# Written-out batch loops and result-counted PSUM banks in three attention stages of an audio tower

**Trace summary.** How to read it: one execution, slowest core, us unless ns; L and a number is a source line. 1 busy time by engine, 2 the same in 40 slices (tenths; PEclk the granted TensorE clock), 3 DMA queues, 4 the chain that set the end, 5 groups by cost and what they waited for, 6 DMA issues and landing times. The chain is left out here.

```text
span 1796.3 us, 30452 instructions
## 1 busy us (share of the span) xinstructions
PE 1454.0 (81%) x10126; PEld 1103.1 (61%) x10126; DVE 1129.3 (63%) x2512; ACT 696.2 (39%) x1429; POOL 284.8 (16%) x217
## 2 busy tenths in 40 slices
PE   4577877889888888887698999688487978889676
PEld 3566775566565555654587888677465646657435
DVE  5666655756765775783464443557576766767596
ACT  1122230544443544354354553343123423233385
POOL 1111113012013003100000003651312220200000
PEclk8678896989888888989799999889798989899987
DMA  4000035043135026130712333320546252231001
GB/s 131 0 1 1 0 104 138 4 140 103 36 104 140 13 76 165 51 106 2 241 46 69 103 101 100 83 70 10 154 128 169 61 156 54 95 87 27 4 1 69
DMA packets 102597, 141.11 MB, mean 79 GB/s; under 512 B 30467, under 2 KB 91372, under 8 KB 102444
## 3 DMA queue, kind: packets, MB, share of 16 engines
q1 hardware_dynamic: 85644, 120.67, 23.4%
q0 software_dynamic: 12672, 13.45, 2.8%
q10 hardware_dynamic: 4134, 5.13, 1.0%
HBM read 77.27 MB, written 61.27 MB: 77 GB/s over the span
## 5 line engine op out<-in xcount | busy, mean ns | idle before, releaser
L1267 ACT ACTIVATE b_probs<-b_ps 125x500 f32<-125x500 f32 (+1 forms) x352 | 187.8, 568 | 147.6 <-PE b_ps L1130 134.9
L1517 DVE TENSOR_REDUCE b_neg<-b_ps 125x1 f32<-125x500 f32 (+3 forms) x304 | 183.4, 644 | 71.3 <-PE b_ps L1095 59.9
L1090 PE MATMUL b_ps<-b_k_st,b_q_st 96*125 96x500 bf16 (+3 forms) x512 | 144.7, 348 | 27.1 <-DMA b_k_st<-scratch_stacks 15.3
L1267 ACT ACTIVATE d_probs<-d_ps 125x504 f32<-125x504 f32 (+1 forms) x176 | 100.2, 589 | 170.6 <-PE d_ps L1130 151.6
L1126 PE MATMUL b_ps<-b_q_st,b_k_st 99*125 99x500 bf16 (+3 forms) x512 | 142.7, 340 | 12.7 <-ACT b_probs L1267 10.6
L1517 DVE TENSOR_REDUCE d_neg<-d_ps 125x2 f32<-125x504 f32 (+2 forms) x176 | 114.8, 677 | 49.7 <-PE d_ps L1095 43.9
L181 PE MATMUL c_ps<-c_hd,c_dw_hi 128*128 128x500 f32 x192 | 80.5, 419 | 37.2 <-DVE c_ag L2187 25.5
L1090 PEld LDWEIGHTS b_ps<-b_k_st,b_q_st 96*125 96x125 bf16 x512 | 66.8, 153 | 69.1 <-issue 20.0
L1149 PE MATMUL b_ps<-b_probs,b_v_ext 125*32 125x238 f32 (+6 forms) x1408 | 102.3, 406 | 0.2
L1126 PEld LDWEIGHTS b_ps<-b_q_st,b_k_st 99*125 99x125 bf16 x512 | 65.9, 148 | 58.2 <-ACT b_probs L1267 38.9
L1090 PE MATMUL d_ps<-d_k_st,d_q_st 96*125 96x252 bf16 (+2 forms) x384 | 77.0, 292 | 28.0 <-DMA d_k_st<-scratch_stacks 16.3
(11 more groups left out here) (386 smaller groups left out, 3851.6 us busy)
## 6 DMA issues: line engine op xcount, KB each, us to landing
scratch_stacks<-b_part SPq DMA_DIRECT2D x48, 375.0 KB, 4.9
scratch_stacks<-d_part SPq DMA_DIRECT2D x48, 375.0 KB, 4.3
b_q_st<-scratch_stacks SPq DMA_DIRECT2D x16, 562.5 KB, 5.1
b_k_st<-scratch_stacks SPq DMA_DIRECT2D x16, 562.5 KB, 7.0
d_q_st<-scratch_stacks SPq DMA_DIRECT2D x16, 562.5 KB, 5.1
d_k_st<-scratch_stacks SPq DMA_DIRECT2D x16, 562.5 KB, 6.6
c_xrows<-scratch_slots SPq DMA_DIRECT2D x54, 128.0 KB, 2.1
c_ew_raw<-in_L_ffn_ew_dram SPq DMA_DIRECT2D x24, 256.0 KB, 5.7
```

What stands on the lines that cost most here:

```text
L1090: mm = pe.matmul(out[:, k], q_st[0:STACK, hh, i * TT:(i + 1) * TT], k_st[0:STACK, hh, k0:k0 + n], start=k == 0, stop=True, skip_group_chec ...
L1267: act.activation(dst, second_out(x, unit), ACT.Exp).then_inc(c["exp"].sem, 1)
L1517: dve.tensor_reduce(dst, ps[:TT, bank, 0:per * n].rearrange("p (m n) -> p m n", n=n), AX_X, ALU.max, negate=True).then_inc(free_sem(t, p), 1)
```

**Timings so far.**

| what | value |
|---|---|
| median of three runs | 1799.04 us (1791.28 to 1800.35) |
| the profiled execution, its span | 1796.3 us |
| TensorE matmul busy | 1454.0 us, 81% |
| VectorE busy | 1129.3 us, 63%, 2512 instructions |
| ScalarE busy | 696.2 us, 39% |
| GpSimd busy | 284.8 us, 16% |

**Computes.**

```python
h = _L0_tok_ref(x, L0_tok_W, L0_tok_b)                                  # EWMA both ways, then a projection
h = h + _L0_attn_ref(_layernorm(h), L0_attn_Wq, L0_attn_Wk, L0_attn_Wv) # stage a: one head of 256, causal with k=1
h = h + _L0_ffn_ref(_layernorm(h), ...)      # stage b: 16 heads of 16, causal, router; stage c: feed-forward, experts
h = h + _L1_attn_ref(_layernorm(h), L1_attn_Wqkv, L1_attn_Wout)         # stage d: 16 heads of 16, window of 128
h = h + _L1_ffn_ref(_layernorm(h), ...)      # stage e: two linear layers on integers

# inside b and d, per batch and head
q, k = _apply_rope(q, k)                     # d only
scores = jnp.einsum('bqhd,bkhd->bhqk', q, k) / np.sqrt(hd)
scores = jnp.where(allowed, scores, -inf)
attn = jax.nn.softmax(scores, axis=-1)
o = jnp.einsum('bhqk,bkhd->bqhd', attn, v)
```

**Change tried.** The register loop goes: all four batches are written out, every wait is on a constant, and tiles are sliced with constants. The semaphores free0 to free3 go: TensorE waits on the semaphore of the result whose computation read the bank last (a function emptied names it), so VectorE and ScalarE no longer wait for their own result and raise another semaphore. The maxima of the first pass count on one new semaphore, maxed, and the step that joins them waits on it once where it waited on four. Six kinds of small memsets to a tile called waiter, some in front of groups of instructions after a wait, go as well, and so does the start of all semaphores at 1. The order of steps is sorted from the same places in time.

```diff
-class Trips:
+class Order:
     def __init__(self, steps, length, units):
...
-    def run(self, eng, step, skip=0):
-        for t, steps in ((-1, self.before[skip:]), (0, self.first)):
-            for s in steps:
-                step(t, *s)
-        with eng.Fori(1, B - 1) as t:
-            for s in self.middle:
-                step(t, *s)
-        for t, steps in ((B - 1, self.last), (B, self.after)):
-            for s in steps:
-                step(t, *s)
+        placed = sorted(((at + length * b, b, args, name) for at, (name, args) in steps for b in range(B)),
+                        key=lambda x: x[0])
+        self.steps, self.times, self.unit_of = [], [], []
...
+    def run(self, step, skip=0, later={}):
+        left = range(skip, len(self.steps))
+        for k in sorted(left, key=lambda k: self.times[k] + later.get(self.steps[k][0], 0.0)):
+            step(*self.steps[k])
...
+    def emptied(n):
+        kind, b, args = order.unit_of[n]
+        if kind == "uT":
+            return "uT_lo", at("uT_lo", b, args[0] + 1)
+        if kind == "qk":
+            n, ec, s = args
+            return ("rope_mul", at("rope_mul", b, 8 * n + 4 * s + 2 * ec + 2)) if local else \
+                   ("rest", at("rest", b, 4 * n + 2 * s + ec + 1))
...
+        if kind == "first":
+            return "maxed", at("maxed", b, args[0] * len(firsts) + args[1] + 1)
+        if kind == "turn":
+            return "negT", at("negT", b, 2 * args[0] + args[1] + 1)
+        if kind == "back":
+            return "o", at("o", b, args[0] + 1)
...
-            pe.wait_ge(free_sem(t, p), c[f"free{units % NS}"].at(trip, units // NS))
-            return SIDE[units % NS]
+                name, count = emptied(n - NS)
+                pe.wait_ge(c[name].sem, count)
+            return bank_of(n)
...
                 dve.tensor_reduce(dst, ps[:TT, bank, 0:per * n].rearrange("p (m n) -> p m n", n=n),
-                                  AX_X, ALU.max, negate=True).then_inc(free_sem(t, p), 1)
+                                  AX_X, ALU.max, negate=True).then_inc(c["maxed"].sem, 1)
             elif kind == "maxima":
-                for back in range(1, NS + 1):
-                    dve.wait_ge(c[f"free{(units - back) % NS}"].sem,
-                                c[f"free{(units - back) % NS}"].at(trip, (units - back) // NS + 1))
+                dve.wait_ge(c["maxed"].sem, at("maxed", b, (g + 1) * len(firsts)))
...
                 dve.tensor_tensor(o[:, i].rearrange("p (h d) -> p h d", d=HD), rows[:, :, 0:HD],
                                   rden[:, i].unsqueeze(2).to_broadcast([TT, H, HD]), ALU.mult)\
                    .then_inc(c["o"].sem, 1)
-                dve.wait_ge(c["o"].sem, at("o", t, which, i + 1))
-                dve.sem_inc(free_sem(t, p), 1)
```

More of the change, by code:

```diff
@@ L22 @@
 LN_EPS = 1e-5
-FIRST = 1
 SEGS = ((0, BANK), (BANK, T))
@@ L168, in count_at @@
[L168 to L176, removed]
+        placed = sorted(((at + length * b, b, args, name) for at, (name, args) in steps for b in range(B)),
+                        key=lambda x: x[0])
+        self.steps, self.times, self.unit_of = [], [], []
+        for at, b, args, name in placed:
+            self.steps.append((name, b, args, len(self.unit_of)))
+            self.times.append(at)
+            if name in units:
+                self.unit_of.append((name, b, args))
@@ L285, in keys, with ahead @@
             return (j * TT + 1 if j else 0), min(T, (j + 1) * TT + 1)
-        def ahead(name, eng, kind, args, t, which):
-            if kind == "next" and isinstance(t, int) and t == B - 1 and which == 0:
+        def ahead(name, eng, kind, args, b):
+            if kind == "next" and b == B - 1:
                 early.step(name, eng, args[0])
-            elif kind == "prepare" and isinstance(t, int) and t == 0 and which == 0:
+            elif kind == "prepare" and b == 0:
                 if name == "dve" and args[0] != 1:
@@ L337, in _, with side, step @@
             pe.wait_ge(set_lo, 3)
[L338 to L347, removed]
+            def side(n):
+                if n >= 2:
+                    name, count = emptied(n - 2)
+                    pe.wait_ge(c[name].sem, count)
+                return bank_of(n)
+            def step(kind, b, args, n_unit):
+                ahead("pe", pe, kind, args, b)
+                if kind == "next" and args[0] == 0 and b == B - 1:
+                    pe.wait_ge(c["exp"].sem, at("exp", b, 0))
                 if kind == "tok":
                     (g,) = args
-                    pe.wait_ge(c["ew"].sem, at("ew", t, which))
-                    bank = side(t, p)
+                    pe.wait_ge(c["ew"].sem, at("ew", b))
+                    bank = side(n_unit)
                     for i in (2 * g, 2 * g + 1):
@@ L358, in step @@
                     t0, t1 = UT[args[0]]
-                    pe.wait_ge(c["u"].sem, at("u", t, which, t1))
-                    bank = side(t, p)
+                    pe.wait_ge(c["u"].sem, at("u", b, t1))
+                    bank = side(n_unit)
                     for kc in range(KC):
@@ L369, in step @@
                     s0, s1 = HALVES[s]
-                    pe.wait_ge(c["uT_lo"].sem, at("uT_lo", t, which))
-                    bank = side(t, p)
+                    pe.wait_ge(c["uT_lo"].sem, at("uT_lo", b))
+                    bank = side(n_unit)
                     for kc in range(KC):
@@ L420, in step @@
                     n = i + 1
-                    pe.wait_ge(c["pT_lo"].sem, at("pT_lo", t, which, i + 1))
-                    pe.wait_ge(c["v_lo"].sem, at("v_lo", t, which, (n + 1) // 2))
-                    bank = side(t, p)
+                    pe.wait_ge(c["pT_lo"].sem, at("pT_lo", b, i + 1))
+                    pe.wait_ge(c["v_lo"].sem, at("v_lo", b, (n + 1) // 2))
+                    bank = side(n_unit)
                     for j in range(n):
@@ L428, in step @@
                     mm.then_inc(c["unit_mm"].sem, 1)
-            trips.run(pe, step)
+            order.run(step)
         @block.scalar
@@ L443, in _, with step @@
                    .then_inc(set_hi, 1)
-            def step(t, kind, which, args, p):
-                bank = bank_of(t, p)
-                ahead("act", act, kind, args, t, which)
+            def step(kind, b, args, n_unit):
+                bank = bank_of(n_unit)
+                ahead("act", act, kind, args, b)
                 if kind == "uT":
                     t0, t1 = UT[args[0]]
-                    act.wait_ge(c["unit_mm"].sem, unit_done(t, p))
+                    act.wait_ge(c["unit_mm"].sem, unit_done(n_unit))
                     act.activation(uT_hi[:, :, t0 * TT:t1 * TT],
@@ L480, in step @@
                        .then_inc(c["pT_hi"].sem, 1)
-            trips.run(act, step)
+            order.run(step)
         @block.gpsimd
@@ L486, in _, with step @@
             pool.memset(decay[:], 0.9).then_inc(set_const, 1)
-            own.start(pool, c)
             pool.memset(zeros[:], 0.0).then_inc(zeroed, 1)
             early.prepare("pool", pool)
-            def step(t, kind, which, args, p):
-                ahead("pool", pool, kind, args, t, which)
+            def step(kind, b, args, n_unit):
+                ahead("pool", pool, kind, args, b)
                 if kind == "norm":
-                    if isinstance(t, int) and t == -1:
+                    if b == 0:
                         pool.wait_ge(load, REST_LOADS)
-                    pool.wait_ge(c["ve"].sem, at("ve", t, which))
+                    pool.wait_ge(c["ve"].sem, at("ve", b))
                     pool.tensor_tensor(rstd[:], rstd[:], half[:], ALU.pow).then_inc(c["rstd"].sem, 1)
@@ L506, in step, with ema @@
                             .then_inc(c["rope_sum"].sem, 1)
[L508 removed]
+            order.run(step)
         @block.vector
         def _(dve):
[L512 to L515 removed]
+            def ema(b):
+                dve.tensor_scalar(xs[:], x_sb[:, b, :], 0.1, None, ALU.mult).then_inc(c["xs"].sem, 1)
+                dve.wait_ge(c["xs"].sem, at("xs", b))
+                dve.tensor_tensor_scan(fwd[:], decay[:], xs[:], x_sb[:, b, 0:1], ALU.mult, ALU.add)\
                    .then_inc(c["scan"].sem, 1)
[L517 removed]
+                dve.tensor_tensor_scan(bwd[:, ::-1], decay[:], xs[:, ::-1], x_sb[:, b, T - 1:T], ALU.mult,
                                        ALU.add).then_inc(c["scan"].sem, 1)
[L519 removed]
+                dve.wait_ge(c["scan"].sem, at("scan", b))
                 dve.tensor_tensor(ew[:], fwd[:], bwd[:], ALU.add).then_inc(c["ew"].sem, 1)
@@ L536, in _, with step @@
                    .then_inc(set_lo, 1)
-            def step(t, kind, which, args, p):
-                bank = bank_of(t, p)
-                ahead("dve", dve, kind, args, t, which)
-                if kind == "tok" and args[0] == 0 and isinstance(t, int) and t == -1:
+            def step(kind, b, args, n_unit):
+                bank = bank_of(n_unit)
```

(167 more changed lines are left out.)

365 lines of the change are left out of this document (154 added, 211 removed).

**Predicted.** It took the TensorE-VectorE exchange through few PSUM banks in b, d and a as the bound, neither engine full; 33 us from removed waits plus some 7 us made 1799 less 40, about 1759 us, range 1718 to 1796.

**Effect.** Change in run time: -3.0%.

The kernel after takes 1742.89 us (median of four runs, 1738.84 to 1747.32), against 1799.69 us for the kernel before beside it. The ratio is 0.9698, with a 95% interval of 0.9670 to 0.9726: 54 us are gone, between 49 and 59; the two medians lie 57 apart.

A forecast was written before the change was run, and what follows sets the result against it.

The forecast's parts named there:

- VectorE's waits on its own results: On VectorE's queue in a, b and d: removing them before increments frees at most 100 us, about 33 us of it gained.
- The price of one: On VectorE's queue after a result such as b_o: a wait on the own result before an increment costs about 0.3 us.
- The third: In a, b and d: about a third of the at most 100 us of removed queue time counts, 33 us.
- The count of 336: Waits with increments on VectorE: about 21 times a batch in a, 38 in b, 25 in d, 336 in all.
- a longer wait: In a and b VectorE already waits 60 us in 52 waits for TensorE; there removed time only lengthens the wait.
- The mis-sized term: Memsets, the loop's register and branch work on all engines, and banks released earlier: some 7 us together.
- The clock: In b, d and a: earlier bank release closes some of TensorE's 197 us standstill, lifting its clock; within the 7 us.
- The other side: Written-out trips need instruction fetch and removed waits lay in VectorE's slack: about 1810 us; slower by over 0.5% 0.08.

**Why the prediction was right, and which term was mis-sized.**

**What carries the gain.** The prediction said that VectorE's waits on its own results, in front of the increments that released PSUM banks, are the main cost, and that about a third of them shows in the time. That held for wait and increment together. With the bank release changed alone, the loop kept, the kernel took 1757.5 us against 1798.3 (ratio 0.9775, 40 us of the 54). This is the main cause: VectorE no longer stops behind each such result, and TensorE takes the bank on the result's own semaphore. With the waits and increments put back in the kernel after, it took 1769.0 us, 26 more. The wait without an increment gave back only 11 of these 26 (1759.3 us), and roughly so, as its interval overlaps that of the kernel after. The other 15 come with the increment that has to wait; whether through VectorE's longer queue or through TensorE hearing later of the free bank was not separated.

**The price of one.** The prediction priced a wait and its increment at 0.3 us from a gap on VectorE's timeline, and counted 336, so 100 us of queue. The runs took that gap apart: from a result's end to the next independent reduction it is 0.23 us in the loop of the kernel before, 0.15 with wait and increment on constants, 0.04 with the wait alone, and 0.08 us of overlap with neither or with the increment alone. So 0.12 us is the wait, 0.11 the increment that has to wait, and the last 0.08 the register instruction that computes the next count, which belongs to the loop; an increment that waits for nothing costs nothing (1746.1 us with all of them put in, ratio 0.9692). The Trainium skill, Perfetto Trace Analysis, section "Sequencer-only Instruction (DRAIN, etc)", says that neither the semaphore wait nor the propagation of such an instruction is in its profiled duration; this trace agrees, since the record of the instruction that waits and increments is 0.02 us long and its cost of 0.11 us is seen in the gap between its neighbours.

**The third.** The prediction took a third of the 100 us without a row that gives this share. It forecast 33 us, and the release brought 40 in the loop and 29 on constants. The size is right; that it is so near is partly luck, for the traces show two shares behind it. The count of 336 is right, but only at 185 of these places does the next instruction overlap once the wait is gone; at the others VectorE stands still there for something else. At the 185, gap against gap, the kernel before has some 53 us more than the kernel after, wait and increment on constants 44 and the wait alone 21. Of these, 40, 26 and 11 us came out in the time: half to three quarters and not a third. Part of the rest became a longer wait, as forecast: with the waits and increments taken out again, on constants, the time that VectorE stands still for TensorE in a, b and d is 260 us where it was 243.

**The mis-sized term.** The prediction gave "some 7 us together" to the memsets, the loop's register and branch work, and the banks released earlier with the lift of TensorE's clock. The loop is the part that was too small. With it alone written out the kernel took 1774.9 us, 25 less; with the new release in place it is still worth 14 (0.9775 to 0.9698), and that is the size by which the 54 us exceed the 40 that were forecast. Of the 25, 11 are the jump back: the middle trips one after the other with the trip number still in a register took 1789.5 us. The traces put 3.6 us of that in the stretch of b with the jump and 6.2 in that of d: a standstill of 1.83 us on TensorE in b and of 4.4 us on VectorE in d, and behind each a granted clock of 0.67 and 0.66 where it is 1.00 without the jump. The other 14 are put down to register instructions, by elimination. The step that failed was to look at busy time and waits for other engines alone: register instructions are in neither, though VectorE executed 730 of the arithmetic kind and TensorE 738; of these none and 216 stayed. The prediction did not read the row of a 4.4 us standstill of VectorE that no engine ended, which was in the trace of the kernel before. The memsets were rightly small: waits and increments on constants without them (0.9844) and with them (0.9861) can't be told apart.

**The clock.** That TensorE's clock would rise was right: 0.877 to 0.891 on average, and 28.7 us of the profiled 59.6 us are shorter busy time of the same 10126 matmuls, the other 30.9 us less standstill. It is read here as the way in which the shorter gaps show, and not as a cause beside them: every kernel here that was faster by 20 us or more had a higher granted clock (0.885 to 0.891 in the profiled executions, against 0.877). That the clock falls behind a gap is seen at the two jumps; for the many gaps of the release it was not taken apart.

**Why the parts don't add.** The loop alone written out brought 25 us, the release alone changed 40; that makes 65, and both together gave 54. VectorE's timeline shows a place where the two save the same time: behind a wait for an own result, the register instruction for the next count adds 0.08 us (gaps of 0.23 us in the loop, 0.15 on constants), but in the loop without that wait the next reduction overlaps by 0.07 us as if there were no register instruction. Writing out the loop removes these 0.08 us, and so does dropping the wait. Added up over the places where it can show, that is some 8 us of VectorE's queue (the 53 us of gaps above become 45 with the loop alone written out), of which only a part reaches the time. So it explains some of the 11 us that are missing and not all; the 11 are themselves uncertain by about 9, and the remainder stays open.

**The other side.** The feared growth of the program text did not show: instruction fetch moved 1.86 MB before and 1.79 MB after by the page's two instruction queues. The written-out loop was faster, not slower.

**What to carry to other kernels.**

Release a buffer on the semaphore of the instruction that last read it. A wait on an engine's own result in front of an increment holds up that engine each time, even when the increment itself would be free; here the pair cost 0.23 us of queue on constants. Multiply this only by the places where the next instruction is ready to go, 185 of 336 here; about 60% of that sum (26 of 44 us) reached the end time. A loop in hardware over a long body has a price that busy time doesn't show: read its jump back as a standstill without a releaser and a lower clock behind it, and look for its register instructions where the queue has just stopped for a wait, since elsewhere they are done ahead.

**What the runs showed of the hardware.**

- A jump back cost 3.6 us in b and 6.2 in d (the stretches with the jump, against the same trips one after the other) and nothing in a. Only in b did a branch instruction show it (3.76 us on TensorE's queue, 1.83 us of standstill); in d it was a standstill of VectorE of 4.4 us behind a branch of normal length (0.07 us). Behind both TensorE's granted clock was 0.67 and 0.66, and 1.00 at about the same work without the jump.
- VectorE overlaps two independent instructions by 0.08 us. A bare wait for the first one's result makes that a gap of 0.04 us, 0.12 more, and a separate instruction that waits for it and increments adds another 0.11 us.
- A register instruction added 0.08 us behind such a wait and nothing where the queue did not stop.
- An increment between two such instructions, without a wait, left the overlap of 0.08 us as it was; some 430 of them more in one execution left the time where it was (ratio 0.9692 against 0.9698).
